# Attention scores in two pairs of banks in turn, maxima by 512 keys from single banks over all eight steps

### What is the reference?

```python
top_u = max(1, L // TOP_FACTOR)                      # 409
_, top_idx = jax.lax.top_k(query_norms, top_u)
Q_sel = jnp.take_along_axis(Q, top_idx[:, :, None], axis=1)
scores = jnp.einsum('bud,bld->bul', Q_sel, K) * scale
attn = jax.nn.softmax(scores, axis=-1)
out_sel = jnp.einsum('bul,bld->bud', attn, V)
out_full = out_full.at[jnp.arange(BH)[:, None], top_idx].set(out_sel)
```

### What was edited?

The exponentials' scores get two pairs of banks, used in turn. To make room the two maxima buffers shrink to one bank each, so a chunk is 512 keys and a head has thirteen chunks. They are spread over all eight steps. The copy of the queries stays at step 2, and the taking of the output moves to step 1. In TensorE's order the weighing moves behind the chunks, the gather and the rows of its step.

```diff
-    FULL = 2 * (QT - 1)
+    FULL = 4 * (QT - 1)
     CH = FULL + 1
-    EARLY = 3
+    EARLY = 7
     QUERIES_AT = 0
-    OUT_AT = 2
+    OUT_AT = 1
+    AGAIN_AT = 2
-    CHUNKS_AT = {0: ((1, 3), (1, 4)), 2: ((1, 5), (1, 6)), 4: ((2, 0), (2, 1)), 6: ((2, 2),)}
+    CHUNKS_AT = {0: ((1, 7), (1, 8)), 1: ((1, 9),), 2: ((1, 10), (1, 11)), 3: ((1, 12),),
+                 4: ((2, 0), (2, 1)), 5: ((2, 2),), 6: ((2, 3), (2, 4)), 7: ((2, 5), (2, 6))}
-        top = m.sb("top", [P, QT - 1, 2], F32)
+        top = m.sb("top", [P, QT - 1, 4], F32)
-        ps_max = [m.ps(f"ps_max{k}", [P, 2, 512]) for k in range(2)]
-        ps_exp = m.ps("ps_exp", [P, PER, 512])
+        ps_max = [m.ps(f"ps_max{k}", [P, 512]) for k in range(2)]
+        ps_exp = [m.ps(f"ps_exp{k}", [P, PER, 512]) for k in range(2)]
...
                 def max_chunk(h, u, c):
-                    t, half = c // 2, c % 2
+                    t, j = c // 4, c % 4
                     ve.wait_ge(max_ready, h * CH + c + 1)
                     if c < FULL:
-                        ve.tensor_reduce(top[:, t, half:half + 1], ps[:, :, :].rearrange("p a n -> p (a n)"), AX.X, ALU.max,
-                                         negate=True).then_inc(max_done, 1)
+                        ve.tensor_reduce(top[:, t, j:j + 1], ps[:, :], AX.X, ALU.max, negate=True).then_inc(max_done, 1)
...
-                        if k == OUT_AT and has(i, 1):
+                        if k == AGAIN_AT and has(i, 1):
                             queries_again(i + 1, 1 - u)
...
-                    act.activation(p32[k % PB][:, :, :], ps_exp[:, :, 0:NQ], ACT.Exp, bias=con["p_bias"][:, 0:1],
+                    act.activation(p32[k % PB][:, :, :], ps_exp[k % 2][:, :, 0:NQ], ACT.Exp, bias=con["p_bias"][:, 0:1],
...
                     need(pe, max_done, h * CH + c - 1)
                     if c < FULL:
-                        for s in range(2):
-                            at = half * HALF + s * 512
-                            last = pe.matmul(ps[:, s, :], q_max[u][:, t * P:(t + 1) * P], k_max[u][:, at:at + 512],
-                                             start=True, stop=True)
+                        last = pe.matmul(ps[:, :], q_max[u][:, t * P:(t + 1) * P], k_max[u][:, j * QUARTER:(j + 1) * QUARTER],
+                                         start=True, stop=True)
...
-                    need(pe, p_done, i * STEPS + k)
+                    need(pe, p_done, i * STEPS + k - 1)
...
                 def slot(i, u):
                     for k in range(STEPS):
                         scores(i, u, k, in_turn(i, u, 0))
+                        if k == QUERIES_AT and has(i, 2):
+                            turn_queries(i + 2, u)
+                        if k == GATHER_AT and has(i, 1):
+                            gather_last(i + 1)
+                        for d, c in CHUNKS_AT[k]:
+                            if has(i, d):
+                                scores_for_max(i + d, (u + d) % 2, c, in_turn(i, u, d))
                         if k == TURN_AT and has(i, -1):
                             turn_output(i - 1)
+                        if k == ROWS_AT and has(i, 1):
+                            rows(i + 1)
                         if k == 1 and has(i, -1):
                             for c in (STEPS - 2, STEPS - 1):
                                 weigh(i - 1, 1 - u, c, None)
                         elif k > 1 and k % 2 == 1:
                             for c in (k - 3, k - 2):
                                 weigh(i, u, c, in_turn(i, u, 0))
-                        if k == QUERIES_AT and has(i, 2):
-                            turn_queries(i + 2, u)
-                        if k == GATHER_AT and has(i, 1):
-                            gather_last(i + 1)
-                        for d, c in CHUNKS_AT.get(k, ()):
-                            if has(i, d):
-                                scores_for_max(i + d, (u + d) % 2, c, in_turn(i, u, d))
-                        if k == ROWS_AT and has(i, 1):
-                            rows(i + 1)
```

More of the change, by code:

```diff
@@ L864, in attend @@
     PB = 4
-    FULL = 2 * (QT - 1)
+    FULL = 4 * (QT - 1)
     CH = FULL + 1
-    HALF = L // 2
     QUARTER = L // 4
-    EARLY = 3
+    EARLY = 7
     QUERIES_AT = 0
-    OUT_AT = 2
+    OUT_AT = 1
+    AGAIN_AT = 2
     GATHER_AT = 4
@@ L1048, in max_chunk @@
                     if c < FULL:
-                        ve.tensor_reduce(top[:, t, half:half + 1], ps[:, :, :].rearrange("p a n -> p (a n)"), AX.X, ALU.max,
-                                         negate=True).then_inc(max_done, 1)
+                        ve.tensor_reduce(top[:, t, j:j + 1], ps[:, :], AX.X, ALU.max, negate=True).then_inc(max_done, 1)
                     else:
-                        ve.tensor_reduce(top_last[:, :], ps[:, 0, :], AX.X, ALU.max, negate=True).then_inc(max_done, 1)
+                        ve.tensor_reduce(top_last[:, :], ps[:, :], AX.X, ALU.max, negate=True).then_inc(max_done, 1)
                         ve.wait_ge(max_done, h * CH + CH)
@@ L1191, in scores_for_max @@
                     if c < FULL:
-                        for s in range(2):
-                            at = half * HALF + s * 512
-                            last = pe.matmul(ps[:, s, :], q_max[u][:, t * P:(t + 1) * P], k_max[u][:, at:at + 512],
-                                             start=True, stop=True)
+                        last = pe.matmul(ps[:, :], q_max[u][:, t * P:(t + 1) * P], k_max[u][:, j * QUARTER:(j + 1) * QUARTER],
+                                         start=True, stop=True)
                     else:
                         for j in range(4):
-                            last = pe.matmul(ps[j * HD:j * HD + Q_LAST, 0, :], q_max[u][:, t * P:NQ],
+                            last = pe.matmul(ps[j * HD:j * HD + Q_LAST, :], q_max[u][:, t * P:NQ],
                                              k_max[u][:, j * QUARTER:(j + 1) * QUARTER], start=True, stop=True)
@@ L1228, in scores @@
                         pe.wait_ge(rows_done, i + 1)
-                    need(pe, p_done, i * STEPS + k)
+                    need(pe, p_done, i * STEPS + k - 1)
                     for s in range(PER):
                         at = (k * PER + s) * P
-                        last = pe.matmul(ps_exp[:, s, 0:NQ], k_exp[u][:, at:at + P], q_exp[u][:, :], start=True, stop=True)
+                        last = pe.matmul(ps_exp[k % 2][:, s, 0:NQ], k_exp[u][:, at:at + P], q_exp[u][:, :], start=True, stop=True)
                     last.then_inc(s_ready, 1)
```

### What did one profiled run look like?

One profiled execution on the slowest core, in us unless ns is written; L12 is line 12 of the kernel. 1 busy time (PEld: TensorE's weight loads), 2 busy tenths in 40 slices (PEclk: granted clock), 3 DMA queues, 4 the chain that ended last, 5 costly groups with the idle time before them and its releaser, 6 DMA issues. The chain is left out here.

```text
span 3532.8 us, 51268 instructions
## 1 busy us (share of the span) xinstructions
PE 3195.4 (90%) x16656; PEld 1485.3 (42%) x16656; DVE 2696.1 (76%) x3990; ACT 1032.0 (29%) x1454; POOL 1512.4 (43%) x1311
## 2 busy tenths in 40 slices
PE   5999999025999999999959999999999999999998
PEld 1555544011333333333324555555555555555554
DVE  4677775894666666666628899898998999989985
ACT  1333323001666666666621111111111111111111
POOL 0323332003555555555424444444444444444442
PEclk8999999556999999999979999999999999999999
DMA  5566564301322222232220101000001000010100
GB/s 191 170 202 179 189 200 146 115 0 47 84 79 79 79 79 79 79 82 81 73 82 24 31 30 33 30 27 33 30 30 33 27 33 30 30 33 27 33 21 15
DMA packets 194397, 252.71 MB, mean 72 GB/s; under 512 B 58580, under 2 KB 114260, under 8 KB 193492
## 3 DMA queue, kind: packets, MB, share of 16 engines
q1 hardware_dynamic: 177944, 245.07, 22.6%
q0 software_dynamic: 16384, 6.76, 1.0%
HBM read 154.68 MB, written 97.04 MB: 71 GB/s over the span
## 5 line engine op out<-in xcount | busy, mean ns | idle before, releaser
L1049 DVE TENSOR_REDUCE top<-ps_max 128x1 f32<-128x1024 f32 x384 | 463.3, 1222 | 232.3 <-PE ps_max L1194 229.4
L1137 ACT ACTIVATE p<-ps_exp,p_bias 128x820 f32<-128x820 f32 x512 | 482.9, 943 | 368.0 <-PE ps_exp L1232 362.4
L1243 PE MATMUL ps_out<-p,v_tok 128*33 128x410 f32 x2048 | 403.6, 515 | 0.0
L1013 POOL DMA_INDIRECT o_d<-o_rows,chosen x256 | 248.9, 972 | 342.9 <-DVE o_rows L1084 273.5
L1674 ACT ACTIVATE silu<-f_g 128x512 f32<-128x512 f32 (+1 forms) x192 | 107.8, 562 | 799.5 <-PE f_u L1743 799.5
L1232 PE MATMUL ps_exp<-q_exp,k_exp 98*128 98x410 f16 x1024 | 268.2, 344 | 43.6 <-ACT p L1137 43.6
L1743 PE MATMUL f_g<-gu,xT_lo 128*128 128x512 f16 (+1 forms) x768 | 278.7, 363 | 0.0
L1741 PE MATMUL f_g<-gu,xT_hi 128*128 128x512 f16 (+1 forms) x768 | 278.6, 363 | 0.0
L1742 PE MATMUL f_g<-gu,xT_hi 128*128 128x512 f16 (+1 forms) x768 | 278.5, 363 | 0.0
L994 POOL DMA_INDIRECT q_sel<-q_d,chosen x256 | 243.9, 953 | 79.6 <-issue 62.6
L1741 PE MATMUL f_u<-gu,xT_hi 128*128 128x512 f16 (+1 forms) x768 | 277.9, 362 | 0.0
(11 more groups left out here) (211 smaller groups left out, 6452.2 us busy)
## 6 DMA issues: line engine op xcount, KB each, us to landing
k_max<-k_d SPq DMA_DIRECT2D x192, 128.0 KB, 2.9
k_exp<-k_d SPq DMA_DIRECT2D x192, 128.0 KB, 2.5
v_d<-v SPq DMA_DIRECT2D x16, 1056.0 KB, 7.4
v_tok<-v_d SPq DMA_DIRECT2D x64, 264.0 KB
x<-in_x SPq DMA_DIRECT2D x16, 1024.0 KB, 6.2
q_d<-q SPq DMA_DIRECT2D x16, 1024.0 KB, 6.0
o_d<-zeros SPq DMA_DIRECT2D x16, 1024.0 KB, 8.1
a_in<-o_d SPq DMA_DIRECT2D x64, 256.0 KB, 2.6
```

The costliest lines, as they stand in the source:

```text
L1013: pool.indirect_dma_start(o_rows, bass.IndirectOffsetOnAxis(ap=con["chosen"][0:n, t, h:h + 1], axis=0), o_rows_of[u][0:n, t, :], None).the ...
L1049: ve.tensor_reduce(top[:, t, half:half + 1], ps[:, :, :].rearrange("p a n -> p (a n)"), AX.X, ALU.max, negate=True).then_inc(max_done, 1)
L1137: act.activation(p32[k % PB][:, :, :], ps_exp[:, :, 0:NQ], ACT.Exp, bias=con["p_bias"][:, 0:1], scale=scale).then_inc(p_done, 1)
L1243: last = pe.matmul(ps_out[at:at + VCOLS, 0:NQ], v_tok[u][:, t, :], p32[k % PB][:, s, :], start=k == 0, stop=k == STEPS - 1)
```

### How fast was the old version?

| what | value |
|---|---|
| median of the runs | 3537.55 us (3536.14 to 3539.56) |
| profiled execution: its own time, its span | 3534.74 us, 3532.8 us |
| from 1200 to 1300 us: TensorE, VectorE, ScalarE, GpSimd busy | 95.81, 66.75, 60.71, 58.27 us |
| same stretch: granted clock | 1.00 |
| two score matmuls to the next group, start to start | 0.36 us (1211.06 to 1211.42) |
| four maxima matmuls to the next group, start to start | 0.88 us (1211.82 to 1212.70) |
| turning of the output to weighing, weighing to scores | 0.43 us, 1.50 us (1205.62, 1206.05, 1207.55) |

### What was predicted before the run?

TensorE was taken as the limit in attention: minus 0.60 and about plus 2.03 us a head, less about 0.1 overlap, plus 1.3 times 63 heads, plus 82 us, other stages unchanged: 3618 us, range 3588 to 3640.

### Faster or slower?

Slower: a run takes 1.2% more time than it did.

The kernel became slower: 3580.28 us against 3536.85 us, a ratio of 1.0122 (95% interval 1.0105 to 1.0140), 43 us more. The profiled execution spans 3578.5 us, 45.7 more than before.

A forecast was written before the change was run, and what follows sets the result against it.

The forecast's parts named there:

- waits for exponentials that go: Attention, TensorE ahead of scores: waits for exponentials holding the single pair of banks vanish, gaining 0.60 us a head.
- wait of chunk 9, close behind chunk 7: Chunk 9 comes one chunk and one score pair behind its neighbour, 0.80 us, so TensorE waits 0.35 us.
- wait of chunk 12, close behind chunk 10: Chunk 12 comes one chunk and one score pair behind its neighbour, 0.80 us, so TensorE waits 0.35 us.
- wait of chunk 2, behind the top rows: Step 5: chunk 2 needs chunk 0's bank, reduced after the top rows; free at 1.53, wanted at 0.95, wait 0.58 us.
- waits of chunks 3 and 4, behind the division: Step 6: chunk 3 needs chunk 1, reduced after the division, 0.16 us; chunk 4 needs chunk 2, one reduction later, 0.46.
- wait of chunk 6: Step 7: chunk 6 waits for its single maxima bank, about 0.13 us.
- sum of the maxima waits: All TensorE waits for single maxima banks in one head: about 2.03 us added, before about 0.1 of hidden overlap.
- net: Growth of one head: minus 0.60 plus about 2.03, less about 0.1 of overlap, plus 1.3 us.
- VectorE's additional work: Twelve reductions of 0.68 us for six of 1.22, 0.84 us more a head, said to have room by itself.
- 0.1 of hidden overlap: About 0.1 us a head taken off the growth as hidden overlap, from 1.4 to 1.3 us.
- 63 equal heads: Attention stage: the growth of 1.3 us a head was multiplied by 63 heads, giving plus 82 us.
- The way to the other side: Reductions return banks in time nearly everywhere, 0.60 us a head gained whole, about 3500 us; chance of faster 0.08.

### Why the prediction had the direction right and the size wrong

The main cause of the measured slowdown (3580.3 us against 3536.9) is that each maxima chunk now owns one bank of two, so TensorE, which works in order, waits for VectorE's 512-key reductions. With these reductions cut short in the changed kernel (they read 64 of their 512 keys), and nothing changed in the order or the matmuls, it took 3477.1 instead of 3580.3 us: 103 us, 1.66 us in each head. With the reductions of the kernel before cut short as well (128 of 1024 keys), a head stayed at 14.53 us, so there they were off the path. The second pair of score banks did what it was for. It can give back 0.82 us a head at most: with the exponentials cut short (64 of 410 queries), the kernel before took 3481.1 instead of 3535.5 us, and a head 13.72 instead of 14.54. Both cut kernels have heads of 13.72 us, so the matmul streams of the old and the new order are equally long to about 0.1 us, and 1.66 less 0.82 is the 0.84 us by which a head grew (14.54 to 15.38). No run has 512-key chunks in more than two banks, so that it is the number of banks, and not the chunks' size, is read from where the waits stand and was not tested by itself.

Point by point, in us a head:

| step of the prediction | predicted | measured |
|---|---|---|
| waits for exponentials that go | 0.60 | 0.82 |
| wait of chunk 9, close behind chunk 7 | 0.35 | 0.37 |
| wait of chunk 12, close behind chunk 10 | 0.35 | 0.29 |
| wait of chunk 2, behind the top rows | 0.58 | 0.55 |
| waits of chunks 3 and 4, behind the division | 0.16, 0.46 | 0.11, 0.38 |
| wait of chunk 6 | 0.13 | none seen |
| sum of the maxima waits | 2.03, less 0.1 for overlap | 1.70 by distances, 1.66 by the run with short reductions |
| net | +1.3 | +0.84 |

The mechanism held: but for chunk 6, the same chunks wait, in the same steps, for the reason given. VectorE's additional work had room, too: in 100 us of the stage it was busy 64.91 us after the change and 66.75 before. What failed is the sum, in two terms that err to the same side, and in the number of heads.

First, the gain was read from the idle time of the profile, 0.60 us a head. Idle time begins where the record of the last matmul ends, and the next can start before that: two score matmuls have a record of 0.52 us, and where nothing is waited for the next group starts 0.36 us after them. Measured by starts, the waits for exponentials ahead of the scores of steps 3, 7 and 5 were 0.42, 0.30 and 0.07, and the last showed no idle time at all. That is 0.22 us a head too little gain, 13 us over 60 heads.

Second, the price of the maxima waits was too high, for the most part at step 6. The prediction counted 0.68 us for each reduction, the duration of one that stands alone. In a run of four without a gap they took 2.48 us, one about 0.60 after the other. The division was taken to release VectorE 1.72 us after the turning had begun, as it did in the head that was read; in 33 of the first 61 heads of either kernel it is 1.62, and 1.67 on the mean. So chunks 3, 4 and 6 waited 0.49 and not 0.75. Chunk 12 waited 0.29 and not 0.35, since its matmuls follow scores after 0.44 even without a wait, and not after 0.36. With the 0.1 of hidden overlap that the prediction took off, for which no row or run gives a source, the price was 0.27 us a head too high (1.93 for 1.66), 16 us over 60 heads.

Third, 63 equal heads were taken. Sixty grew by 50.8 us together, and the last two shrank by 5.0, because without maxima the kernel before waited over 1 us for exponentials ahead of the scores of odd steps, and the changed one does not. Three heads at 1.3 and the 5.0 are 9 us.

The forecast of 3618 us is 38 us too high, and these three terms carry it (13, 16 and 9 us). The way to the other side that the prediction named, maxima waits near zero with the gain kept, was put at about 3500 us; the changed kernel with short reductions shows it at 3477 us. It was not reached with full reductions.

Going back to the old order inside the step took 3593.8 us, and going back to one pair of score banks 3627.0. So within this arrangement both parts help (by 14 and 47 us), and the waits for the shrunk maxima buffers cost more than they bring. A third single bank for the maxima wasn't tried; the kernel's eight are given out (two for the maxima, four for the scores, one for the output, one for all that is turned or gathered).

The Trainium skill, page "Perfetto Trace Analysis", section "Optimizing Scalar/DVE Operations", says that a VectorE operation has a fixed cost that depends on the memory it reads, and that the latency a profile shows is longer than that, since its tail overlaps with the next instruction. The trace agrees that the tail overlaps: 0.68 us for a reduction alone, and about 0.60 from one to the next in a run.

### What carries over to other kernels?

A bank taken from a buffer on one side shortens the time that its consumer has: compare the time from the first write of a buffer to its release (here 0.42 us until the reduction starts, 0.68 of reduction and about 0.07 until TensorE goes on, 1.17 in all) with the distance in the in-order stream until it is wanted again (0.80), at each place of the schedule. Two waits that end at the same step cover each other, so neither their prices nor their gains add up (the second pair of score banks was worth 0.82 us a head where exponentials were the only wait, and 0.6 beside the waits for maxima). Size the waits of a pipelined engine by the distances between starts against those in a stretch without a wait, and count the heads at the ends of the pipeline by themselves.

### What did the hardware show beyond what was expected?

- VectorE's reductions of 512 elements a partition from a bank took 0.68 us alone, 1.29 us for two, 1.89 for three and 2.48 for four in a run: each further one adds about 0.60. So splitting six reductions of 1024 (1.22 us) into twelve of 512 raised VectorE's busy time on them by only 25 us of 463, not by the 54 that the durations of single ones would give (384 times the difference of 2 x 0.68 and 1.22).
- TensorE's idle time in the profile understated each of these waits: 0.22 shown for 0.37, 0.22 for 0.29, 0.40 for 0.55, 0.35 for 0.42, 0.24 for 0.30, none for 0.07.
